# A recommender's cross network spread over three tiles of VectorE's work, and its second layer on four banks

## What was changed

The cross network of a chunk was worked on VectorE in two tiles (pairs 0 and 1 in the odd one, 2 to 4 in the next); now pair 0 stands in the odd tile, 1 to 3 in the next, and 4 in the one after it. Its multiplication by the first row is another instruction with the same result. The second layer's shift moves from before tile 1 into tile 2 on TensorE, and the weights' maximum into tile 2 on VectorE; the scale of the second layer's weights is set from 8 tiles' statistics in place of 14, that of the third from two column groups in place of three. The folded second weights lie in slots of `nat` in place of the transposed input's; the first fold takes 5 blocks, the second 3 (before: 6 and 2). The second layer's results go through four banks in place of five. `HELD` is 4 in place of 2: TensorE reads out 4 tiles and VectorE 12. GpSimd makes the low parts of the last column group as well.

```diff
-    SEEN1 = TILES - 2
-    SEEN2 = N2 - 1
-    HELD = 2
+    SEEN1 = TILES // 2
+    SEEN2 = N2 // 2
+    HELD = 4
     READS = TILES - HELD
...
-        w2 = xT_sb[:, 0:M1 * L2].bitcast(f16).rearrange("p (k s m) -> p k s m", k=M1, s=2)
-        assert M1 * L2 <= KT * C
+        w2 = nat[:, 2:4, :].rearrange("p s f -> p (s f)")[:, 0:M1 * L2].bitcast(f16).rearrange(
+            "p (k s m) -> p k s m", k=M1, s=2)
...
-        ring2 = [*tp, *acc, yb[0]]
-        ring3 = [tp[1], yb[1], acc[0], acc[1], yb[0], tp[0]]
+        ring2 = [*tp, *acc]
+        ring3 = [*yb, *tp, *acc]
...
-        EARLY = M1 - 2
+        EARLY = M1 - 3
...
-            sp.wait_ge(s_hi, GROUPS * TILES)
-            x_in(0)
-            x_in(1)
             sp.wait_ge(s_acc, M1 * TILES)
             h_in(1)
             sp.dma_start(w3_raw[:, :, :], w3t).then_inc(s_w3, 16)
             h_in(2)
             h_out(TILES - 1)
             h_in(3)
+            sp.wait_ge(s_w2l, M1)
+            x_in(0)
             sp.wait_ge(s_acc2, M2)
+            x_in(1)
+            sp.wait_ge(s_acc2, M2 * 2)
             x_in(2)
...
-            for j in range(N2 - 1):
+            for j in range(N2):
...
                 sum_squares_h(t - 1)
                 relu_h1(t, [0])
                 upper_h(t - 1)
-                relu_h1(t, [1])
-                if t == SEEN1:
-                    root(1, M1)
+                relu_h1(t, [1, 2])
                 if t % 2:
                     spread_rows(t // 2)
-                relu_h1(t, range(2, 5))
+                relu_h1(t, [3, 4])
+                if t == SEEN1 + 1:
+                    root(1, M1)
...
-                if k == 0:
-
-                    act.wait_ge(s_acc, M1 * (TILES - 2))
-                    act.wait_ge(s_yused, CHUNKS - 1)
                 act.wait_ge(s_fold1, 1 if k < EARLY else 2)
                 nc.scalar.activation(w2[:, k, 0, :], w2_raw[:, k, :], ACT.Copy, scale=s2[:, k:k + 1]).then_inc(s_w2h, 1)
             t = TILES - 1
+            root(2, EARLY)
+            upper_w2(0)
             relu_h1(t, [5])
-            root(2, EARLY)
-            for k in range(2):
-                upper_w2(k)
+            upper_w2(1)
+            upper_w2(2)
             relu_h1(t, [6])
-            upper_w2(2)
+            upper_w2(3)
             relu_h1(t, [7])
-            for k in range(3, EARLY - 1):
-                upper_w2(k)
+            upper_w2(4)
             root(3, M1 - EARLY)
-            for k in range(EARLY - 1, M1):
...
+                        root(4, KT)
+                    if j == 2 and m == 1:
                         for g in range(GROUPS):
                             act.wait_ge(s_afull, g + 1)
                             nc.scalar.copy(a_row[:, GK * g * PT:(GK * g + width(g)) * PT],
                                            row_banks[g % 2][:, 0:width(g) * PT]).then_inc(s_arow, 1)
-                    if j == 1 and m == 2:
-                        root(4, KT)
+                        root(5, M2)
                     relu_h2(j, m)
                     upper_h2(j, m)
-            root(5, M2)
...
-                    step(q, v.tensor_tensor(yk, yk, spread[:, 0, :].unsqueeze(1).broadcast_to([PT, n, C]), ALU.mult))
+                    step(q, v.scalar_tensor_tensor(out=yk, in0=spread[:, 0, :].unsqueeze(1).broadcast_to([PT, n, C]),
+                                                   scalar=1.0, in1=yk, op0=ALU.mult, op1=ALU.mult))
...
-            second_weights()
             tile_scale(1)
...
+                if t % 2:
+                    if c:
+                        y_pair(c - 1, 4)
+                        y_done(c - 1)
+                    hidden_scale(t - 1)
+                    if t == 3:
+                        second_scale()
+                    row_numbers(c)
+                    lower_h(t - 1)
+                    y_pair(c, 0)
+                    if t == SEEN1 + 1:
+                        ask_w2()
+                else:
+                    y_pair(c - 1, 1)
+                    hidden_scale(t - 1)
                     y_pair(c - 1, 2)
-                hidden_scale(t - 1)
-                if t == 1:
-                    second_scale()
-                if t % 2:
-                    row_numbers(c)
-                    y_pair(c, 0)
                     lower_h(t - 1)
-                    y_pair(c, 1)
-                else:
+                    if t == SEEN1 + 2:
+                        scale_w2()
                     y_pair(c - 1, 3)
-                    lower_h(t - 1)
-                    if t == SEEN1:
-                        ask_w2()
-                    y_pair(c - 1, 4)
-                    y_done(c - 1)
+                    if t == 2:
+                        second_weights()
                 h1_statistics(t, range(5))
-                if t == SEEN1:
-                    scale_w2()
                 tile_scale(t + 1)
...
-            def lower_h2(m):
-                j = N2 - 1
-                dve.wait_ge(s_h2h, M2 * j + m + 1)
-                v.tensor_tensor(h2p[j][:, 1, m, :], h2f[j % 2][:, m, :], h2p[j][:, 0, m, :],
-                                ALU.subtract).then_inc(s_h2l_last, 1)
...
             t, c = TILES - 1, CHUNKS - 1
             h1_statistics(t - 1, range(5, M1))
+            y_pair(c - 1, 4)
+            y_done(c - 1)
             hidden_scale(t - 1)
             row_numbers(c)
+            lower_h(t - 1)
             y_pair(c, 0)
-            lower_h(t - 1)
-            y_pair(c, 1)
             link(h1_statistics(t, range(EARLY)))
             fold1(2, range(EARLY))
-            lower_w2(range(2))
+            lower_w2(range(EARLY))
             link(h1_statistics(t, range(EARLY, M1)))
             fold1(3, range(EARLY, M1))
-            lower_w2(range(2, M1))
+            lower_w2(range(EARLY, M1))
             hidden_scale(t)
             scales2()
             means1()
             dve.sem_inc(s_fold1, 1)
             lower_h(t)
-            y_pair(c, 2)
+            y_pair(c, 1)
             bias_2()
-            y_pair(c, 3)
-            y_pair(c, 4)
+            for h in range(2, YBLOCKS // 2):
+                y_pair(c, h)
             y_done(c)
             fold_y()
             cross_constants()
+
             h2_statistics(0, range(M2))
+            h2_statistics(1, range(M2))
+            ask_w3()
+            held_weights()
             dve.wait_ge(s_arow, GROUPS)
-            read_out(1)
-            held_weights()
-            read_out(1)
-            h2_statistics(1, range(M2))
-            third_weights()
-            read_out(4)
+            read_out(3)
+            third_shift()
+            scale_w3()
             h2_statistics(2, range(M2))
-            ask_w3()
-            read_out(1)
-            scale_w3()
+            read_out(2)
             h2_statistics(3, range(2))
             fold2(6, range(2))
             lower_w3(range(2))
-            lower_h2(0)
-            lower_h2(1)
+            read_out(1)
             h2_statistics(3, [2])
             fold2(7, [2])
             lower_w3([2])
-            lower_h2(2)
             h2_statistics(3, [3])
             fold2(8, [3])
             lower_w3([3])
-            lower_h2(3)
             bias_3()
             for q in range(M3 * N2):
+                if q < READS - 6:
+                    read_out(1)
                 last = h3_statistics(q)
...
-                if t == 1 and n == SUM_2_AT:
-                    pe.wait_ge(s_hscale, 1)
+                if t == 2 and n in SHIFT2_AT:
+                    m = SHIFT2_AT[n]
+                    pe.wait_ge(s_w2, 16)
+                    last = shift(side[:, SH2:SH2 + M2], w2_raw, e1, M1, [m])
+                    if m == M2 - 1:
+                        last.then_inc(s_shift2, 1)
+                if t == 3 and n == SUM_2_AT:
+                    pe.wait_ge(s_hscale, t)
                     total(s_2ask, 1, SUM_2, part2[:, 0:1], s_2sum)
...
-            pe.wait_ge(s_w2, 16)
-            shift(yb[1], w2_raw, e1, M1, M2).then_inc(s_shift2, 1)
...
-                    if i == len(ring2) - 1:
-                        pe.wait_ge(s_yused, CHUNKS)
-                    if i >= len(ring2):
-                        pe.wait_ge(s_h2, i - len(ring2) + 1)
+                    pe.wait_ge(s_h2, i - len(ring2) + 1)
                     for k in range(M1):
-                        if j == 1 and m == M2 - 1 and k < GROUPS:
+                        if j == 2 and m == 1 and k < GROUPS:
                             if k == 0:
                                 pe.wait_ge(s_ay, 1)
                                 pe.wait_ge(s_bias2, 1)
                             spread_weights(k)
-                        if j == 1 and m == M2 - 1 and k == GROUPS:
+                        if j == 2 and m == 1 and k == GROUPS:
                             pe.wait_ge(s_hscale, TILES)
                             total(s_yask, 1, SUM_Y, mx_y[:, :], s_ysum)
                             total(s_fin1, 1, FIN, fin_sum[:, 0:3], s_fin1_ps)
```

(118 more changed lines are left out.)

## What the kernel has to compute

```python
NT, V, E = (26, 6250, 90)                     # NUM_NUM = 13
D = NT * E + NUM_NUM                          # 2353
L1, L2, L3 = (1024, 512, 256)

def _bn(x, g, b):
    mu = jnp.mean(x, axis=0)
    var = jnp.var(x, axis=0)
    return (x - mu) * jax.lax.rsqrt(var + EPS) * g + b

emb = emb_tables[jnp.arange(NT)[None, :], categorical_input]
x = jnp.concatenate([emb.reshape(emb.shape[0], -1), numerical_input], axis=1)
h = _bn(jax.nn.relu(x @ w1.T + b1), g1, be1)
h = _bn(jax.nn.relu(h @ w2.T + b2), g2, be2)
h = h @ w3.T + b3
xc = x
for i in range(3):
    s = xc @ cross_alphas[i]
    xc = xc * s[:, None] + cross_bias[i] + xc
z = jnp.concatenate([xc, h], axis=1)
z = _bn(z, bn_g, bn_b)
return jax.nn.sigmoid(z @ wf.T + bf)
```

## The kernel as it stood

| | before |
|---|---|
| median of 3 runs | 763.01 us (762.88 to 763.95) |
| profiled execution | 763.93 us, its span 762.0 us |
| TensorE matmul busy | 633.5 us (83%) |
| VectorE busy | 576.1 us (76%) |
| GpSimd busy | 429.4 us (56%), of it 412.4 us in 416 gathers |
| ScalarE busy | 258.6 us (34%) |
| chain that ended last | VectorE 51%, TensorE 38%, ScalarE 4%, GpSimd 3%, issue 3% |
| granted TensorE clock | 0.93 on average |

### Its profile

One profiled execution on the slowest core, in us unless ns is written; L12 is line 12 of the kernel. 1 busy time (PEld: TensorE's weight loads), 2 busy tenths in 40 slices (PEclk: granted clock), 3 DMA queues, 4 the chain that ended last, 5 costly groups with the idle time before them and its releaser, 6 DMA issues.

```text
span 762.0 us, 20857 instructions
## 1 busy us (share of the span) xinstructions
PE 633.5 (83%) x9012; PEld 565.9 (74%) x9012; DVE 576.1 (76%) x1536; ACT 258.6 (34%) x458; POOL 429.4 (56%) x433
## 2 busy tenths in 40 slices
PE   0069897999799799979979988997599694999937
PEld 0059887999799799979979988997599441554427
DVE  5879149877795897878679687867966887597791
ACT  0084333243234324233333323324142323434410
POOL 5777777777777777777777777777400002131000
PEclk9999689999999999999989998999999897999975
DMA  8953535354453535535354553533410941064060
GB/s 316 394 102 38 101 40 126 40 127 97 71 127 40 127 39 128 125 40 129 40 127 72 95 128 38 129 40 62 93 75 8 377 159 64 17 265 164 14 241 1
DMA packets 25629, 84.15 MB, mean 110 GB/s; under 512 B 9904, under 2 KB 10304, under 8 KB 21184
## 3 DMA queue, kind: packets, MB, share of 16 engines
q0 software_dynamic: 13312, 19.20, 22.8%
q1 hardware_dynamic: 12224, 63.61, 21.7%
HBM read 57.52 MB, written 25.26 MB: 109 GB/s over the span
## 4 chain that ended last, share of the span: by engine, by line
DVE 51%; PE 38%; ACT 4%; POOL 3%; issue 3%; DMA 1%; DVEq 0%; SPq 0%; ACTq 0%
DVE yb L741 15%; PE acc L1090 7%; PE acc L1091 7%; PE acc L1092 7%; DVE y_stats L747 6%; DVE yb L729 6%; DVE yb L735 6%; PE tp L1118 4%; POOL nat L375 3%; DVE arena L679 3%; DVE h_stats L685 2%; DVE nat L937 2%; DVE xT_sb L659 2%; ACT xT_sb L407 2%; PE tiny L1327 2%
## 5 line engine op out<-in xcount | busy, mean ns | idle before, releaser
L375 POOL DMA_INDIRECT nat<-table,index x416 | 412.4, 991 | 131.9 <-issue 126.5
L1090 PE MATMUL acc<-xT_sb,arena 128*128 128x128 f16 x2304 | 411.0, 222 | 12.5 <-ACT arena L419 10.1
L1091 PE MATMUL acc<-xT_sb,arena 128*128 128x128 f16 x2304 | 410.8, 222 | 0.0
L1092 PE MATMUL acc<-xT_sb,arena 128*128 128x128 f16 x2304 | 410.6, 222 | 0.0
L1090 PEld LDWEIGHTS acc<-xT_sb,arena 128*128 128x128 f16 x2304 | 231.2, 100 | 14.6 <-ACT arena L419 11.3
L1091 PEld LDWEIGHTS acc<-xT_sb,arena 128*128 128x128 f16 x2304 | 229.8, 100 | 1.6
L1092 PEld LDWEIGHTS acc<-xT_sb,arena 128*128 128x128 f16 x2304 | 229.8, 100 | 0.0
L741 DVE SCALAR_TENSOR_TENSOR yb<-spread,vec_sb,yb 128x256 f32<-128x256 f32 x304 | 122.6, 483 | 0.0
L419 ACT ACTIVATE arena<-acc,vec_sb,iv_h 128x128 f32<-128x128 f32 x128 | 56.9, 456 | 148.0 <-PE acc L1160 147.9
L407 ACT ACTIVATE xT_sb<-tp,sc_x 128x512 f16<-128x512 f32 (+1 forms) x77 | 49.6, 665 | 123.2 <-DVEq L652 89.3
L1118 PE MATMUL tp<-const_sb,nat 128*128 128x128 f32 x293 | 54.6, 318 | 43.1 <-DVE xT_sb L659 39.2
(11 more groups left out here) (278 smaller groups left out, 829.8 us busy)
## 6 DMA issues: line engine op xcount, KB each, us to landing
x_spill<-nat SPq DMA_DIRECT2D x14, 1176.5 KB
nat<-x_spill SPq DMA_DIRECT2D x14, 1176.5 KB, 5.3
arena<-w1t SPq DMA_DIRECT2D x4, 2048.0 KB, 17.9
h_spill<-arena SPq DMA_DIRECT2D x16, 512.0 KB, 3.7
nat<-table,index POOLq DMA_INDIRECT x416
arena<-h_spill SPq DMA_DIRECT2D x3, 2048.0 KB, 9.0
w_raw<-w2t SPq DMA_DIRECT2D x1, 2048.0 KB, 34.3
nat<-h_spill SPq DMA_DIRECT2D x1, 2048.0 KB, 8.5
```

The lines of the kernel that those rows point to most:

```text
L375: nc.gpsimd.indirect_dma_start(nat[:, s, f * E:(f + 1) * E], None, table_rows, bass.IndirectOffsetOnAxis(ap=index[:, t, f:f + 1], axis=0), ...
L1090: mm(out, w(0), x(0), start=first, stop=False)
L1091: mm(out, w(0), x(1), start=False, stop=False)
L1092: return mm(out, w(1), x(0), start=False, stop=last)
```

## A guess before measuring

The prediction took GpSimd's gathers as the loop's floor, letting the last tile start only some 10 us earlier. Its terms, 10 + 4.5 + 5.5 + 3 = 23 us less 5 us set aside, gave 745 us, range 737 to 754 us.

## Measured

Run time went down by 2.7%.

The changed kernel takes 742.77 us (median of 4 runs, 739.91 to 743.19) beside 763.41 us before: a ratio of 0.9725, with a 95% interval of 0.9711 to 0.974. The prediction said 745 us, in a range of 737 to 754 us.

A forecast was written before the change was run, and what follows sets the result against it.

The forecast's parts named there:

- GpSimd's gathers cap the loop: Loop over 16 tiles: gathers, 33.6 us a tile up to 544.5 us, set a floor the change does not touch.
- the fifth pair fills VectorE's wait for the broadcast rows: Loop, VectorE: the fifth pair of the chunk before fills this wait; counted within the 10 us.
- the 10 us for head and loop: Shift's 10.86 us ahead of tile 1 and VectorE's wait for broadcast rows: 10 us together, the floor's limit.
- The fold: Behind the loop: five blocks, placed free of the transposed input, take 4.5 us off TensorE's 7.4 us wait for folded weights.
- The four banks: Second layer: 10.5 us wait for yb0 becomes 5 us idle for first evictions, which need the bias; 5.5 us counted.
- The last stretch: Kernel's end, VectorE: one read-out fewer, and the first read-outs ahead of the first statistics, take off 3 us.
- its two more tiles: Last stretch: two more tiles for TensorE to read out fit into its wait of 13.6 us.
- The 13.67 us of last matmuls: Kernel's end: the single-column matmuls, 13.67 us, stay.
- The 5 us set aside: Subtracted from the gain: second weights' maximum in tile 2's VectorE work, and ScalarE's order counting with four banks; 5 us.
- Slower, as three full pairs in even tiles: Loop: VectorE becomes the limit, each 65 us chunk grows 3 us, giving 768 us; chance of slower by over 0.2%: 0.03.

## Afterwards

### Why the time was right and some of its steps were not

**The main cause.** The kernel became 20.6 us faster because TensorE no longer waits for the cross network in the middle of the second layer. Before, the fifth result of that layer needed a bank in which VectorE was still working the last chunk of the cross network: TensorE stood for 10.5 us, and what came earlier ahead of that point made the wait longer. With the fifth bank and its wait put back into the changed kernel it took 762.14 us beside 742.77 us: 19.4 us, with a wait of 17.7 us in place of 10.5 us. The wait itself is only about half of the gain. The other half is work ahead of it, the second layer's start 8.0 us earlier above all, which counts only once the wait is gone: a kernel with the changed head and loop, but with the wait, was not measurably faster (762.69 us). How much four banks alone would give to the kernel before was not run and is not shown.

**That GpSimd's gathers cap the loop** was right for the changed kernel. With one gather of 26 left out of each tile from the fifth on, it took 729.45 us, 13.3 us less, and the kernel before 763.19 us, unchanged. In the changed kernel the gathers hold 56% of the chain that ended last, and the time in which an engine waited for nothing shown, nearly all of it between gathers, 18%. That the fifth pair fills VectorE's wait for the broadcast rows was right too: it fell from 26.2 to 10.4 us.

**The size of that cap, and so the 10 us for head and loop, was wrong.** The last gather of the kernel before starts at 544.5 us and the last tile's squares at 557.7 us. Of the 13.2 us between them I took some 10 us to be free. But the rows are there only 7.25 us after the start of the last gather, which the changed kernel starts at 545.6 us, and the squares could move only to 553.0 us: 4.7 us. The 10.86 us of small matmuls ahead of tile 1 were on the path of the kernel before and off that of the changed one, whose time with them put back is 742.86 us. The kernel before with nothing but the changed head and loop took 762.69 us beside 763.32 us, a ratio of 0.9985 with 1 in its interval. A wait that I had not named stood in the same loop: 7.5 us of TensorE in tile 14 for evictions that ScalarE held back behind the root for the second weights' scale. The change asks for that scale in tile 9, from 8 tiles' statistics, and there no such wait is left. No run took this step back alone, so its share is open; with head and loop alone 4.3 us of it stayed and the squares still started right behind the last rows.

**The fold: 4.5 us from five blocks in place of six, and from another place of the folded weights,** named the wrong cause. From the last squares to the second layer's first matmul it is 43.2 us in place of 46.5 us, a gain of 3.3 us. With six blocks folded first the changed kernel took 740.92 us, not slower, and that stretch 39.6 us: five blocks cost 3.5 us there, 3.1 us of it by an eviction that waits behind ScalarE's root. The second layer began at 594.3 us in that run and at 602.2 us with head and loop alone, both with six blocks first and the last squares at 554.7 us. They differ in what VectorE does ahead of the fold: in the one it works one pair of the last chunk there, in the other two, and the fold begins at 587.8 and at 595.5 us. A pair takes 7 us. No run moved the pair by itself; the folded weights' new place, another difference, ends no wait in either trace. I had seen the pair's move only as a cost, behind the fold.

**The four banks: 5 us of idle time in place of 10.5 us.** The direction was right and the size off: TensorE waits for nothing there. The bias is ready at 618.25 us, its first eviction ends at 619.85 us, and TensorE, which began the second layer at 596.2 us, has its first four results to work on until 620.24 us. Besides, the stretches at half clock are gone, the one behind the wait for the bank and the one behind the wait for the fold (granted clock 0.57 from 604 to 608 us before, 1.00 after). From the start of the second layer to the third layer's correction it is 103.3 us in place of 112.7 us, 9.4 us where I had taken 5.5.

**The last stretch: 3 us** was right: from that correction to the end it is 41.9 us in place of 45.1 us. It is 45.1 us too with head and loop alone, which keeps the old end, and 41.9 us in the changed kernel with the fifth bank put back, which has the new one. TensorE took its two more tiles in its wait for VectorE, which fell from 13.6 to 8.4 us. The 13.67 us of last matmuls stayed.

**The 5 us set aside** for the second weights' maximum in tile 2 and for ScalarE's order with four banks were met only in part, and mostly for another reason. The maximum put back ahead of tile 1 changed nothing (742.86 us). An eviction behind ScalarE's root in the last tile costs 3.1 us, but by the fold in five blocks. The wait around the broadcast of the output weights is 2.4 us, where it was 0.6 us before; with the fifth bank put back it is 0.6 us too. The terms were 10 + 4.5 + 5.5 + 3 - 5 = 18 us; the traces show 8.0 + 9.4 + 3.2 = 20.6 us. That the time came out near was in part luck: 6.5 us too much ahead of the second layer stood against 3.9 us too little in it and the 5 us.

**Slower, as three full pairs in even tiles** make VectorE the limit: it did not come; in the changed loop TensorE's waits for VectorE fell from 39.2 to 16.0 us, and those for gathers rose from 3.9 to 29.1 us.

### What to carry to other kernels

Ask of a gain early in a kernel which wait behind it ends at a time that the gain doesn't move: here one bank shared with another engine's long work took back all that came before it, and had to go first. Where one engine's queue runs without a stop, its end is a floor for the loop; measure it at the moment when the data is there and not at the last instruction, and prove it by giving that engine less to do in both kernels. A work item that another engine's result must wait for is best moved behind it, even if its total stays.

### What the runs showed of the hardware

The rows of the last indirect gather were usable 7.25 us after the start of its instruction in the changed kernel, 6.3 us after its end; with 12 gathers less the squares started again 7.5 us after the start of the last gather (529.5 and 537.0 us). I had allowed some 3 us for that.

In these traces a wait of TensorE cost more than its length. In the kernel before, the granted clock was 0.61 over the 10 us of the wait and 0.58 over the 3 us behind it; with head and loop alone it was 0.50 over 5.5 us, and in that stretch matmuls of 512 columns start 0.43 us apart, twice the 0.22 us of full clock. That is 1.2 GHz in place of 2.4 GHz. The Trainium skill says in "TensorE: Matmul & The Clock Gate", section "Part 1: The HAM clock gate", that the throttled state is the default and that activity releases it; these rows agree, as the matmuls start 0.22 us apart again from 642.5 us on in the kernel with head and loop alone.

The product of a pair in another form of instruction made no difference: 80 of them took 49.5 us before (664 ns each) and 49.3 us after (663 ns).
